# Self attention in one pipeline over both batches: exponentials stationary, values with a ones column moving

**Profile.** How to read it: one execution, slowest core, us unless ns; L and a number is a source line. 1 busy time by engine, 2 the same in 40 slices (tenths; PEclk the granted TensorE clock), 3 DMA queues, 4 the chain that set the end, 5 groups by cost and what they waited for, 6 DMA issues and landing times.

```text
span 1014.7 us, 16469 instructions
## 1 busy us (share of the span) xinstructions
PE 928.7 (92%) x4996; PEld 740.5 (73%) x4996; DVE 688.5 (68%) x1022; ACT 617.7 (61%) x1156; POOL 342.5 (34%) x423
## 2 busy tenths in 40 slices
PE   2489897699999999999999999897899999999997
PEld 2357686488787778788787778596677777777775
DVE  6446555788888888888888888555655555555554
ACT  1466655598899898898899898744222222222222
POOL 5133334052232424242232422163244433433440
PEclk9779998799999999999999999899999999999999
DMA  4000000000000000000000000201011111111111
GB/s 146 0 1 1 1 0 0 1 16 17 1 16 0 16 0 16 0 0 16 0 0 0 0 0 1 60 6 32 32 47 47 47 44 35 46 47 47 47 31 42
DMA packets 10778, 21.62 MB, mean 21 GB/s; under 512 B 2465, under 2 KB 5153, under 8 KB 10530
## 3 DMA queue, kind: packets, MB, share of 16 engines
q1 hardware_dynamic: 10754, 21.32, 6.7%
HBM read 20.27 MB, written 1.05 MB: 21 GB/s over the span
## 4 chain that ended last, share of the span: by engine, by line
PE 62%; DVE 15%; issue 12%; ACT 8%; POOL 2%; DVEq 0%; DMA 0%; ACTq 0%; POOLq 0%; SPq 0%
PE banks L1739 8%; PE banks L1737 8%; PE banks L1738 8%; PE banks L1501 6%; DVE nmax L1141 3%; PE banks L1512 3%; DVE pT_l L1147 3%; PE banks L1697 3%; PE banks L1513 3%; PE banks L1699 3%; PE banks L1698 3%; PE banks L1491 3%; PE banks L1394 3%; PE banks L1492 2%; DVE k_st L1136 2%
## 5 line engine op out<-in xcount | busy, mean ns | idle before, releaser
L1147 DVE TENSOR_TENSOR pT_l<-banks,pT_h 128x512 fp32r<-128x512 f32 x256 | 168.0, 687 | 60.3 <-ACT pT_h L762 56.0
L1141 DVE TENSOR_REDUCE nmax<-banks 128x1 f32<-128x1024 f32 x128 | 156.7, 1224 | 9.6 <-PE banks L1492 3.5
L1501 PEld LDWEIGHTS banks<-ident,probs 128*128 128x128 f32 x1024 | 121.3, 140 | 46.5 <-DVE pT_l L1147 22.1
L1501 PE MATMUL banks<-ident,probs 128*128 128x128 f32 x1024 | 149.9, 274 | 5.1 <-DVE pT_l L1147 2.6
L762 ACT ACTIVATE pT_h<-banks 128x512 fp32r<-128x512 f32 x256 | 144.7, 597 | 9.2 <-PE banks L1501 4.9
L756 ACT ACTIVATE probs<-banks,nmax 128x1024 f32<-128x1024 f32 x128 | 142.7, 1115 | 6.3 <-DVE nmax L1141 5.2
L1512 PE MATMUL banks<-pT_h,v_hl 128*128 128x512 f32 x256 | 120.7, 471 | 3.6 <-DVE pT_l L1147 3.3
L1737 PE MATMUL banks<-nT_h,wf_h 128*128 128x512 f32 x272 | 118.8, 437 | 1.6 <-DVE hid L1269 1.6
L885 ACT ACTIVATE hid_h<-hid 128x512 fp32r<-128x512 f32 x68 | 43.0, 632 | 123.6 <-DVE hid L1272 111.9
L532 POOL TENSOR_TENSOR o_all<-o_all,o_low 64x512 f32 (+1 forms) x32 | 41.2, 1286 | 205.9 <-ACT o_low L769 205.9
L1739 PE MATMUL banks<-nT_h,wf_l 128*128 128x512 f32 x272 | 107.5, 395 | 0.0
(11 more groups left out here) (237 smaller groups left out, 1976.8 us busy)
## 6 DMA issues: line engine op xcount, KB each, us to landing
wf_raw<-wf_dram SPq DMA_DIRECT2D x34, 384.0 KB, 3.0
wraw<-wx_dram SPq DMA_DIRECT2D x8, 384.0 KB, 3.0
x_sb<-x_dram SPq DMA_DIRECT2D x2, 512.0 KB, 4.0
ctxT<-ctxT_dram SPq DMA_DIRECT2D x1, 1024.0 KB, 7.9
out_dram<-y_out SPq DMA_DIRECT2D x4, 256.0 KB, 2.5
sel<-sel_dram SPq DMA_DIRECT2D x1, 768.0 KB, 6.7
wqkv<-wqkv_dram SPq DMA_DIRECT2D x1, 384.0 KB, 6.0
wp<-wp_dram SPq DMA_DIRECT2D x1, 256.0 KB, 6.5
```

Of the source, the lines that this page charges most:

```text
L1141: dve.tensor_reduce(nmax[:, h * QB + q:h * QB + q + 1], banks[:, S_BANK + 2 * (q % 2):S_BANK + 2 * (q % 2) + 2] .rearrange("p a n -> p (a ...
L1147: dve.tensor_tensor(pT_l[:, kb % 4], banks[:, PT_BANK + kb % 2], pT_h[:, kb % 4].bitcast(F32), ALU.subtract).then_inc(pTl_ok, 1)
L1501: mm = pe.transpose(banks[:, PT_BANK + kb % 2, q * P:(q + 1) * P], probs[:, h, q, kb * P:(kb + 1) * P], ident[:])
```

**Timings so far.**

| | before |
|---|---|
| median time of 3 runs (lowest, highest) | 1016.9 us (1014.93, 1019.7) |
| span of the profiled execution | 1014.7 us |
| PE busy | 928.7 us, 92% |
| DVE, ACT, POOL busy | 68%, 61%, 34% |
| the attention pipeline, 55.30 to 174.00 us | 118.70 us |
| in it: PE, DVE, ACT, POOL busy | 103.55, 63.95, 72.32, 40.91 us |
| in it: mean granted TensorE clock | 0.93 |

**Computes.**

```python
q, k, v = ...                      # 16 query heads, 4 key/value heads, 16 wide; q and k normalised, rotated
k = jnp.repeat(k, 4, axis=1); v = jnp.repeat(v, 4, axis=1)
mask = (cols <= rows) & (cols > rows - 128)
scores = jnp.where(mask, einsum('bhqd,bhkd->bhqk', q, k) / sqrt(16), -inf)
y = einsum('bhqk,bhkd->bhqd', softmax(scores), v)
x = x + y.transpose(0, 2, 1, 3).reshape(B, T, C) @ Wproj.T
```

**Modification.** The exponentials become the stationary operand, and one head's 16 value columns with a column of ones become the moving one, so a result has queries on partitions and each head takes 17 columns of a bank; all 16 heads of a tile share one bank. VectorE divides straight from PSUM, once for each tile. TensorE transposes the divided tile back (`turn_y`), and the high and low parts of it are made from PSUM. The table `va`, its memsets, the four copies that place the values and the copies of results and sums are gone. The loops over batches are written out into one pipeline of 32 units.

```diff
-        va = sa("va", [P, TILES, NKV, REP, 2 * GW], F32)
+        v1 = sa("v1", [P, TILES, NKV, HD + 1], F32)
...
-            pool.memset(va[:], 0.0).then_inc(ones_ok, 1)
-            pool.wait_ge(ones_ok, 1)
-            for r in range(REP):
-                pool.memset(va[:, :, :, r, GW + r * HD:GW + (r + 1) * HD], 1.0).then_inc(ones_ok, 1)
+            pool.memset(v1[:, :, :, HD:HD + 1], 1.0).then_inc(ones_ok, 1)
...
+            def copy_yh(f):
+                act.wait_ge(yT_ps, f + 1)
+                if f:
+                    act.wait_ge(proj_ps, f)
+                act.activation(yh[:], banks[:, Y_BANK_A, 0:C].rearrange("p (k n) -> p k n", k=KC), ACT.Copy)\
+                    .then_inc(yh_ok, 1)
...
-                for r in range(REP):
-                    last = act.activation(va[:, t % TILES, :, r, r * HD:(r + 1) * HD],
-                                          qkv[:, tile, QKC:QKV].rearrange("p o (g d) -> p (o g) d", g=NKV), ACT.Copy)
-                last.then_inc(v_placed, 1)
+                act.activation(v1[:, f % TILES, :, 0:HD], qkv[:, f, QKC:QKV].rearrange("p (g d) -> p g d", g=NKV),
+                               ACT.Copy).then_inc(v_placed, 1)
...
-            def copy_out(unit, n):
-                t, g = n // NKV, n % NKV
-                act.wait_ge(pv_done, unit + 3)
-                rows = slice(GW * (g % 2), GW * (g % 2) + GW)
-                act.activation(rowsum[rows, t % 2, g // 2], banks[GW:2 * GW, n % 2, 0:P], ACT.Copy)
-                act.activation(y[rows, t % 2, g // 2], banks[0:GW, n % 2, 0:P], ACT.Copy).then_inc(y_ok, 1)
...
+            for f in range(NT):
+                for g in range(NKV):
+                    u = f * NKV + g
+                    if u + 1 < UNITS:
+                        exp_unit(u + 1)
+                    if g < 3 and f + 1 < NT:
+                        even_heads(f + 1, f + 1, g)
+                    if g == 1 and f + 2 < NT:
+                        place_v(f + 2)
+                    if g == 1 and f >= 1:
+                        copy_yh(f - 1)
+                    if g == 3 and f + 2 < NT:
+                        high_heads(f + 2, f + 2)
+            copy_yh(NT - 1)
...
+            def divide(f):
+                dve.wait_ge(pv_done, (f + 1) * NKV + 2)
+                o = banks[:, f % 2, 0:NH * (HD + 1)].rearrange("p (h d) -> p h d", d=HD + 1)
+                dve.reciprocal(rinv[:, f % 2], o[:, :, HD:HD + 1]).then_inc(rec_ok, 1)
+                dve.wait_ge(rec_ok, f + 1)
+                dve.tensor_tensor(y[:, f % 2].rearrange("p (h d) -> p h d", d=HD), o[:, :, 0:HD],
+                                  rinv[:, f % 2].broadcast_to([P, NH, HD]), ALU.mult).then_inc(y_ok, 1)
...
-                for r in range(REP):
-                    mm = pe.matmul(banks[:, n % 2, 0:P], va[:, t, g, r], E[:, n % 2, 1, r, :], start=(r == 0),
-                                   stop=(t == 0 and r == REP - 1))
-                if t:
-                    pe.wait_ge(mask_ok, b * (UNITS - NKV) + n - NKV + 1)
-                    for r in range(REP):
-                        mm = pe.matmul(banks[:, n % 2, 0:P], va[:, t - 1, g, r], E[:, n % 2, 0, r, :], start=False,
-                                       stop=(r == REP - 1))
+                pe.wait_ge(exp_ok, u + 1)
+                if t:
+                    pe.wait_ge(mask_ok, masked(u))
+                for r in range(REP):
+                    h = REP * g + r
+                    dst = banks[:, f % 2, h * (HD + 1):(h + 1) * (HD + 1)]
+                    mm = pe.matmul(dst, E[:, u % 2, 1, r, :], v1[:, t, g], start=True, stop=(t == 0))
+                    if t:
+                        mm = pe.matmul(dst, E[:, u % 2, 0, r, :], v1[:, t - 1, g], start=False, stop=True)
                 mm.then_inc(pv_done, 1)
...
+            def turn_y(f):
+                pe.wait_ge(y_ok, f + 3)
+                if f:
+                    pe.wait_ge(yl_ok, f)
+                for k in range(KC):
+                    mm = pe.transpose(banks[:, Y_BANK_A, k * P:(k + 1) * P], y[:, f % 2, k * P:(k + 1) * P], ident[:])
+                mm.then_inc(yT_ps, 1)
...
+            for f in range(NT):
+                for g in range(NKV):
+                    u = f * NKV + g
+                    if u + 1 < UNITS:
+                        scores(u + 1)
+                    if g < 3 and f + 1 < NT:
+                        turn_heads(f + 1, f + 1, g)
+                    weigh(u)
+                    if g == 0 and f >= 1:
+                        turn_y(f - 1)
+                    if g == 2 and f >= 1:
+                        project_y(f - 1)
+            turn_y(NT - 1)
+            project_y(NT - 1)
```

More of the change, by code:

```diff
@@ L111, in mk_decoder @@
         kT = sa("kT", [64, TILES, NKV, P], F32R)
-        va = sa("va", [P, TILES, NKV, REP, 2 * GW], F32)
+        v1 = sa("v1", [P, TILES, NKV, HD + 1], F32)
         E = sa("E", [P, 2, 2, REP, P], F32)
-        y = sa("y", [P, 2, KC, P], F32)
-        rowsum = sa("rowsum", [P, 2, KC, P], F32)
+        y = sa("y", [P, 2, C], F32)
+        rinv = sa("rinv", [P, 2, NH, 1], F32)
         yh = sa("yh", [P, KC, P], F32R)
@@ L302, in mk_decoder @@
         rec_ok = sem("rec_ok")
-        yn_ok = sem("yn_ok")
+        yT_ps = sem("yT_ps")
         var_ok = sem("var_ok")
@@ L333, in mk_decoder, with masked @@
         out_done = sem("out_done")
-        UNITS = TILES * NKV
-        def ahead(b, t):
-            return b * TILES + t + 2 if t + 2 < TILES else (b + 1) % B * TILES + t + 2 - TILES
+        UNITS = NT * NKV
+        Y_BANK_A = 3
+        def masked(u):
+            return u + 1 - min(u // NKV // TILES + 1, B) * NKV
         FIRST_JOBS = ((0, "k0"), (0, "k1"), (0, "q"), (1, "k0"), (0, "v0"), (1, "k1"), (0, "v1"))
@@ L433, in rotate @@
             def rotate(f, t):
-                if not (isinstance(f, int) and f == 0):
+                if f:
                     pool.wait_ge(hl_ok, f * 2)
@@ L468, in _ @@
             pool.wait_ge(ctx_in, 16)
[L469 to L472, removed]
+            for f in range(NT):
+                if f + 2 < NT:
+                    rotate(f + 2, f + 2)
+                split_ctx(f)
             pool.wait_ge(x1_ok, NT)
@@ L617, in _ @@
         def _(act):
-            def copy_yh(b, t):
-                act.wait_ge(yn_ok, (b * TILES + t + 1) * KC)
-                if t:
-                    act.wait_ge(proj_ps, b * TILES + t)
-                act.activation(yh[:], y[:, t % 2], ACT.Copy).then_inc(yh_ok, 1)
+            def copy_yh(f):
[4 more added lines that the diff above has]
+                    .then_inc(yh_ok, 1)
             act.wait_ge(var_ok, 1)
@@ L658, in high_heads, with place_v @@
                                ACT.Copy).then_inc(hi_ok, 1)
-            def place_v(tile, t):
-                tile = slice(tile, tile + 1) if isinstance(tile, int) else bass.ds(tile, 1)
-                for r in range(REP):
-                    last = act.activation(va[:, t % TILES, :, r, r * HD:(r + 1) * HD],
-                                          qkv[:, tile, QKC:QKV].rearrange("p o (g d) -> p (o g) d", g=NKV), ACT.Copy)
-                last.then_inc(v_placed, 1)
+            def place_v(f):
+                act.activation(v1[:, f % TILES, :, 0:HD], qkv[:, f, QKC:QKV].rearrange("p (g d) -> p g d", g=NKV),
+                               ACT.Copy).then_inc(v_placed, 1)
             def even_heads(f, t, k):
@@ L675, in even_heads, with exp_unit @@
                     act.activation(kT[:, t % TILES, 0:NKV:2], src[:, 0:NKV // 2], ACT.Copy).then_inc(even_ok, 1)
[L677 to L683, removed]
-                               ACT.Exp, scale=SCALE_A).then_inc(exp_ok, 1)
-            def copy_out(unit, n):
-                t, g = n // NKV, n % NKV
-                act.wait_ge(pv_done, unit + 3)
-                rows = slice(GW * (g % 2), GW * (g % 2) + GW)
-                act.activation(rowsum[rows, t % 2, g // 2], banks[GW:2 * GW, n % 2, 0:P], ACT.Copy)
-                act.activation(y[rows, t % 2, g // 2], banks[0:GW, n % 2, 0:P], ACT.Copy).then_inc(y_ok, 1)
-            act.wait_ge(ones_ok, REP + 1)
+            def exp_unit(u):
+                act.wait_ge(s_ps, u + 1)
+                act.wait_ge(pv_done, u + 1)
+                k0 = 0 if u // NKV % TILES else 1
+                r = 4 + 2 * (u % 2)
+                act.activation(E[:, u % 2, k0:2], banks[:, r + k0:r + 2, :].rearrange("p a (h n) -> p a h n", n=P),
+                               ACT.Exp, scale=SCALE_A).then_inc(exp_ok, 1)
+            act.wait_ge(ones_ok, 1)
             for f in range(2):
-                place_v(f, f)
+                place_v(f)
             high_heads(0, 0)
@@ L701, in _ @@
             high_heads(1, 1)
[L702 to L717, removed]
+            exp_unit(0)
+            for f in range(NT):
[12 more added lines that the diff above has]
+            copy_yh(NT - 1)
             def high_x(j):
@@ L923, in _, with add_x1 @@
         def _(dve):
[L924 to L927, removed]
```

(126 more changed lines are left out.)

**Predicted.** The prediction took TensorE to set the attention pipeline's pace, chiefly through its value products. Its sum was 22 - 3.6 + 3 - 7, about 14 us saved, giving 1003 us, between 991 and 1016.

**Effect.** Slower: a run takes 5.0% more time than it did.

The changed kernel takes 1067.9 us (1064.2 to 1069.0, 4 runs) against 1018.2 us (1014.9 to 1019.7, 4 runs): a ratio of 1.0495, with a 95% interval of 1.0467 to 1.0523. It is slower by 5%. The forecast was 1003 us.

What follows compares the result with a forecast made beforehand.

Steps and rivals of the forecast that it cites:

- the half clock: Attention pipeline: thinner products idle TensorE more often; at half clock some 30 us are added, about 1033 us; slower: 0.12.
- with 17 moving columns, a record should be bounded by its weight load: Value products: near 60 ns a record against 111 ns, 28 us in all against 49.8 us, so 22 us saved.
- The row that gave 60 ns: Nearest profile row for value products: an fp32 matmul of 32 moving columns, eight records starting within about 0.4 us.
- the transposes of the divided tile: Added TensorE work in the attention pipeline: four 128-column records for each of eight tiles, costing 3.6 us.
- the drain: Between the batches, from last value product (110.35 us) to projection (113.29 us): one pipeline gives about 3 us back.
- TensorE's wait for the rotated heads: Start of each tile: the chain through ScalarE and GpSimd doesn't shorten; part of about 7 us taken off the saving.
- ScalarE's copies and VectorE's reciprocals: Attention pipeline: dropped copies and shorter reciprocals lie off the path, with no saving counted.

**Why the prediction was wrong.**

**The main cause is the clock of TensorE.** With 17 moving columns in its value products the attention pipeline ran at a granted clock of 0.50 from end to end, and took 175.8 us from its first score product to the variances behind it, where the kernel before took 119.1 us at a mean of 0.93. When the same products were given 119 columns, by reading the 17 seven times over and with nothing else changed, the pipeline's clock had a mean of 0.91 and the time fell from 1067.9 us to 1002.1 us. When they kept 17 columns but the causal mask's product of 512 columns was done four times in place of once, the time fell too, to 1028.8 us in its one run. Neither the stationary exponentials nor the new order of the units slows the kernel, and a start at the lower clock isn't the reason either: with TensorE kept streaming ahead of the pipeline it began at the higher level, fell within its first tile, and the kernel took 1060.8 us. What it is in a thin stream that keeps the clock down isn't shown.

**The clock was named and mispriced.** The prediction gave the half clock as the strongest way to the other side, at 1033 us and a chance of 0.12 for slower. The price was too low: 1033 us lies some 15 us above the kernel before, and the change measured +49.7 us. A good part of that is the value products. In the changed kernel's chain of waits a unit's value products took 1.52 us in the first tile of a batch and 3.23 us elsewhere, an estimate of 90 us for the 32 units, where the forecast had 28 us and its price of the half clock added some 30 us for everything. The reason given was off as well. It expected TensorE to be idle more often; in fact it was busy 20.00 us of 20 in most of the pipeline. Just before the pipeline of the kernel before, the clock had been 0.54 with TensorE busy 7.57 us of 20, and half clock and waiting were taken for one thing.

**The step that failed in the sum: "with 17 moving columns, a record should be bounded by its weight load", estimated at 60 ns, 22 us saved.** The size is what failed. At the higher clock (with the mask's product done four times) thin records run at 112 ns, against 111 ns with 128 columns. Only the first pair of a unit is shorter, so that a unit of eight took 0.80 us in place of 0.89 us (with TensorE kept streaming ahead of the pipeline). At 0.09 us for each of 32 units the saving is an estimate of 3 us, not 22. At the lower clock a record takes 213 ns with 17, with 68 and with 119 columns alike. That the columns don't set this pace is shown; that the weight load does is what remains, and was not measured alone. The row that gave 60 ns, eight transposes of 32 moving columns, was the wrong neighbour, and the weight-load records of the two lines could have told it:

```profile
L1394 PEld LDWEIGHTS banks<-E,va x256: 190/192/338, 58.5 to 167.2; 128*128 128x128 f32 x128
```

```profile
L1676 PEld LDWEIGHTS banks<-ident,lgT x8: 133/138/138, 704.9 to 705.4; 32*128 32x128 f32 x8
```

Both are of the kernel before (minimum, median and longest ns). The second are transposes of 32 rows: one record for each of 8, with loads of 138 ns. The first are fp32 products: two records for each of 128, with loads of 192 ns. The load was there to be read as longer, by 54 ns; a thin record at the higher clock is longer than the row's 60 ns by 52 ns. That fits the load as what sets the pace, and doesn't prove it.

The Trainium skill, TensorE: Matmul & The Clock Gate, section LDWEIGHTS (loading the stationary operand), puts a load at its number of columns / 1.2, which for 128 columns is an estimate of 107 ns. The pace of 112 ns at the higher clock is near it; the load records of 192 ns and the pace of 213 ns at the lower clock are not, and there the measurement decides.

**A smaller slip in the sum: the transposes of the divided tile.** They were put at 3.6 us, from four records for each tile. An fp32 transpose leaves one record, so there were two for each tile and 16 in all, an estimate of 1.8 us at 111 ns each.

**Missed: the start.** The prediction had no term for the table's memset. It had held up a VectorE step on 8 elements for 6.63 us; without it the first score product came at 48.0 us in place of 55.3 us. Putting a memset of that size back into the kernel of 119 columns moved the first score product by 5.4 us and the time by about 6 us (1009.2 against 1002.1 us, with the kernel before at 1016.4 and 1015.2 us beside them).

**Right: the drain, roughly.** About 3 us were expected from one pipeline over both batches. With 119 columns the pipeline takes 115.9 us in place of 119.1 us, and TensorE's waits for the low part of the attention output fall from 5.9 us to 0.9 us, though the transposes of the divided tile were added. TensorE's wait for the rotated heads doesn't shorten, as forecast: 8.3 us before and with 119 columns. ScalarE's copies and VectorE's reciprocals were off the path between the drains, as forecast; in each drain of the kernel before, copies and a reciprocal of 0.96 us were on it.

The kernel of 119 columns lands at 1002.1 us, next to the forecast of 1003 us, but not by its sum: of the 10.8 us between the two profiled spans the earlier start gave 5.8 us and the pipeline 3.2 us, and the thinner products have no part in it.

**What to carry to other kernels.**

Before making a moving operand thinner, look for what else a record may cost: the weight-load records of that very operation, not of a transpose. And ask what the granted clock will be afterwards; a TensorE that is busy throughout can sit at half clock when what it streams is thin, and then every other product of the stage pays too. Here reading the same columns seven times over took 65 us off.

**What the runs showed of the hardware.**

- A fully busy TensorE (20.00 us of 20) stayed at a granted clock of 0.50 for some 170 us with products of 17 or of 68 moving columns; with 119 columns the pipeline's mean was 0.91, and with 17 beside more wide products the clock was 1.00 from 100 us on, to near the pipeline's end.
- The records of an fp32 product of 128 stationary columns followed each other at one pace whatever the moving columns: 112 ns at the higher clock with 17 and 111 ns with 119, 213 ns at the lower with 17, with 68 and with 119. Only the first pair of a unit was shorter with 17 (0.80 in place of 0.89 us for eight records).
- A GpSimd memset of 6.9 us held a VectorE operation of 0.17 us for 6.63 us, in two kernels, while the operation with two inputs just ahead of it ran through in 0.17 us under the same memset. The Trainium skill, SBUF — State Buffer, section Who interferes with whom, has both: a `tensor_scalar` in a two-port mode waits for the whole GpSimd instruction that was issued first, and one with two SBUF inputs waits only for an instruction that reads SBUF. The trace agrees in who waited (6.63 and 0.17 us); the mode itself stands in no row.
